# A decoder layer on eight cores: loads, masks, waits and the cross spread in another order, and the low parts of the up weights on GpSimd

## The edit

The up weights' load is issued ahead of the second shift row. The bf16 masks are cast by GpSimd and not by VectorE. GpSimd adds the self output bias and makes the low part of the cross key weights earlier, and waits for VectorE's self spread of both tiles before it splits more weights. It makes both low parts of the up weights between the second and the third cosine product, and both low parts of the down weights only after the cross spread of tile 0. ScalarE does `plain(1)` ahead of the up weights' high parts and the second down weights' high part later. VectorE does the cross spread of tile 0 ahead of a norm, a residual and statistics, and no low part of weights. TensorE does the second round of cross scores ahead of an input transpose.

```diff
--- before.py
+++ after.py
@@ -453,8 +453,8 @@
         shift_row(S, 0)
         load_late(1)
         load_ffn("wg")
+        load_ffn("wu")
         shift_row(S, 1)
-        load_ffn("wu")
         move_rows(C, 0, 1)
         load_ffn_down(0)
         load_rows(C, 0, 1)
@@ -482,6 +482,15 @@
                 nc.gpsimd.memset(values(L, t, b)[:, :, :, L.d:L.d + 1], 1.0).then_inc(s_vset, 1)
                 pool.wait_ge(s_vset, n + 2 + b)
 
+        def masks():
+
+            pool.wait_ge(s_pack, 16)
+            for mask, raw in ((mask_q, "mask_q"), (mask_k, "mask_k")):
+                nc.gpsimd.tensor_copy(mask[:].rearrange("p (h n) -> p h n", n=SEQ),
+                                      part[raw].rearrange("p (h n) -> p h n", h=1).to_broadcast([P, 512 // SEQ, SEQ]))\
+                    .then_inc(s_mask, 1)
+            nc.gpsimd.tensor_copy(ident_bf[:], ident).then_inc(s_mask, 1)
+
         def ctx_input(t):
             pool.wait_ge(s_ctx, 16)
             nc.gpsimd.tensor_copy(cx[t][0][:], ctx_raw[t]).then_inc(s_chi, 1)
@@ -526,18 +535,20 @@
         nc.gpsimd.memset(ones[:], 1.0).then_inc(s_ones, 1)
         zero_values(S, 0)
         zero_values(S, 1)
+        masks()
         ctx_input(0)
         ctx_input(1)
+        out_bias(S, 0)
+        out_bias(S, 1)
         cw.split_low(pool, nc.gpsimd, "wv")
+        cw.split_low(pool, nc.gpsimd, "wk")
         sw.split_low(pool, nc.gpsimd, "wo")
         for done in (*S.qkproj, S.vproj):
             pool.wait_ge(done, NT)
         waits_alone(pool)
         pool.dma_start(K3[C][C.SPLIT:C.ROWS_X].bitcast(F16), a["x_k_rows"].to_broadcast([1, NT, NG * TOK]))\
             .then_inc(C.const_rows, 16)
-        out_bias(S, 0)
-        out_bias(S, 1)
-        cw.split_low(pool, nc.gpsimd, "wk")
+        pool.wait_ge(S.spread[1], NT * len(S.spreads(1)))
         cw.split_low(pool, nc.gpsimd, "wq")
         cw.split_low(pool, nc.gpsimd, "wo")
         fw.split_low(pool, nc.gpsimd, "wg", 0)
@@ -547,13 +558,16 @@
         zero_values(C, 0)
         inverse_deviation(S, 0, 1)
         by_cos(1)
+        fw.split_low(pool, nc.gpsimd, "wu", 0)
         out_bias(C, 0)
+        fw.split_low(pool, nc.gpsimd, "wu", 1)
         zero_values(C, 1)
         by_cos(2)
+        inverse_deviation(S, 1, 0)
+        inverse_deviation(S, 1, 1)
+        pool.wait_ge(C.spread[1], len(C.spreads(1)))
         fw.split_low(pool, nc.gpsimd, "wd0")
-        inverse_deviation(S, 1, 0)
         fw.split_low(pool, nc.gpsimd, "wd1")
-        inverse_deviation(S, 1, 1)
         out_bias(C, 1)
         by_cos(3)
         inverse_deviation(C, 0, 0)
@@ -707,15 +721,15 @@
         cw.split_high(act, "wo")
         probs(S, 0, 0)
         probs(S, 0, 1)
-        fw.split_high(act, "wg", 0)
         probs(S, 0, 2)
         probs(S, 0, 3)
+        fw.split_high(act, "wg", 0)
         attn_high(S, 0, 0)
         fw.split_high(act, "wg", 1)
         plain(0)
         attn_high(S, 0, 1)
+        plain(1)
         fw.split_high(act, "wu", 0)
-        plain(1)
         fw.split_high(act, "wu", 1)
         probs(S, 1, 0)
         probs(S, 1, 1)
@@ -732,9 +746,9 @@
         attn_high(S, 1, 1)
         rot_high(2)
         rows_high(0)
-        fw.split_high(act, "wd1")
         spread_q(C, 0)
         input_high(S, 1)
+        fw.split_high(act, "wd1")
         plain(3)
         rot_high(3)
         rows_high(1)
@@ -827,6 +841,8 @@
 
         def spread_q(L, t):
             wait_q_rows(dve, L, t)
+            if L is S and t == 0:
+                dve.wait_ge(s_pack, 16)
             if L is C:
                 dve.wait_ge(S.xscore, S.STEPS * (t + 1))
                 fw.wait(dve, ("wg", "wu")[t])
@@ -929,15 +945,6 @@
             dve.wait_ge(f_act, n + 1)
             nc.vector.scalar_tensor_tensor(hid[n % 2], hid[n % 2], 0.5, ffn_banks(t, j)[1][:],
                                            ALU.mult, ALU.mult).then_inc(f_hid, 1)
-
-        def masks():
-
-            dve.wait_ge(s_pack, 16)
-            for mask, raw in ((mask_q, "mask_q"), (mask_k, "mask_k")):
-                nc.vector.tensor_copy(mask[:].rearrange("p (h n) -> p h n", n=SEQ),
-                                      part[raw].rearrange("p (h n) -> p h n", h=1).to_broadcast([P, 512 // SEQ, SEQ]))\
-                    .then_inc(s_mask, 1)
-            nc.vector.tensor_copy(ident_bf[:], ident).then_inc(s_mask, 1)
 
         def last_hidden_low():
             dve.wait_ge(f_hhi, NT * JOBS)
@@ -964,7 +971,6 @@
             nc.vector.tensor_scalar(cos, cos, -1.0, HALF_PI, ALU.mult, ALU.add).then_inc(step, 1)
 
         angles()
-        masks()
         low(0, 0, 0)
         low(0, 0, 1)
         third_copy(dve, nc.vector, S, 0, 0)
@@ -1019,15 +1025,14 @@
         rot_low(2)
         rows_low(0)
         third_copy(dve, nc.vector, C, 0, 0)
-        normed(S, 1, 0)
+        spread_q(C, 0)
         add_residual(S, 1, 1)
         statistics(S, 1, 1)
-        spread_q(C, 0)
+        maxima(C, 0, 0)
+        normed(S, 1, 0)
         normed(S, 1, 1)
-        maxima(C, 0, 0)
         maxima(C, 0, 1)
         input_low(S, 1)
-        fw.split_low(dve, nc.vector, "wu", 0)
         maxima(C, 0, 2)
         maxima(C, 0, 3)
         maxima(C, 0, 4)
@@ -1038,7 +1043,6 @@
         shifts(C, 0)
         by_sin(3)
         rotated(3)
-        fw.split_low(dve, nc.vector, "wu", 1)
         rot_low(3)
         rows_low(1)
         third_copy(dve, nc.vector, C, 1, 0)
@@ -1376,8 +1380,8 @@
         transpose_attn(S, 1, 1)
         project_out(S, 1, 1)
         max_scores(C, 0, 0)
+        max_scores(C, 0, 1)
         transpose_input(S, 1)
-        max_scores(C, 0, 1)
         max_scores(C, 0, 2)
         max_scores(C, 0, 3)
         project(1, 0)
```

## What the kernel has to compute

```python
x = layernorm(x + self_attention(x))            # 16 heads, causal, ALiBi, biases
x = layernorm(x + cross_attention(x, ctx, pos)) # 32 heads of 8, axial rotation of q and k by pos
x = layernorm(x + (silu(x @ w_gate.T) * (x @ w_up.T)) @ w_down.T)   # 256 -> 1024 -> 256
```

## Baseline

| what | value |
|---|---|
| median of 3 runs | 175.02 us (175.01 to 178.49) |
| profiled execution | 174.41 us |
| its span, slowest of 8 cores (core 5) | 172.9 us (others 167.7 to 172.2) |
| TensorE busy | 125.6 us, 73% |
| VectorE busy | 107.6 us, 62% |
| ScalarE busy | 69.6 us, 40% |
| GpSimd busy | 51.7 us, 30% |
| TensorE busy and granted clock, 35 to 40 us | 0.48 us, 0.50 |
| the same, 40 to 49 us | 8.85 us, 0.53 |
| the same, 54 to 59 us | 0.49 us, 0.97 |
| the same, 75 to 84 us | 1.50 us, 0.50 |
| the same, 84 to 95 us | 7.90 us, 0.50 |
| the same, 125 to 173 us | 41.13 us, 0.98 |

### Profiler output for the unedited kernel

The page is one execution under the profiler, slowest core; times in us unless marked ns, Lnnn a source line. Parts: engine busy times, 40 slices in busy tenths (PEclk is TensorE's granted clock), DMA queues, the critical chain, the costliest instruction groups (busy, mean ns, idle before and its releaser), DMA issues.

```text
span 172.9 us, 3648 instructions; the slowest of 8 cores (167.7 to 172.9 us)
## 1 busy us (share of the span) xinstructions
PE 125.6 (73%) x1212; PEld 103.8 (60%) x1212; DVE 107.6 (62%) x206; ACT 69.6 (40%) x112; POOL 51.7 (30%) x59
## 2 busy tenths in 40 slices
PE   1999979527984497330593279859999999999950
PEld 1678645314773366230492178547789999999940
DVE  0449989996267228888678864955344565357642
ACT  2268992620520565776110791314353421243100
POOL 6004040990237206567302000001101422234411
PEclk9999997555589789855555556995799999999998
DMA  4993402700007006461000000000000000000101
GB/s 126 193 319 109 121 6 71 299 0 0 4 0 246 0 5 165 135 199 47 0 4 0 4 4 0 6 6 4 0 4 0 0 4 0 0 0 6 61 0 63
DMA packets 4449, 9.54 MB, mean 55 GB/s; under 512 B 1138, under 2 KB 2290, under 8 KB 4163
## 3 DMA queue, kind: packets, MB, share of 16 engines
q1 hardware_dynamic: 4208, 9.13, 17.0%
q10 hardware_dynamic: 191, 0.18, 0.7%
q0 software_dynamic: 32, 0.01, 0.0%
HBM read 8.18 MB, written 1.08 MB: 54 GB/s over the span
## 4 chain that ended last, share of the span: by engine, by line
PE 52%; DVE 23%; issue 12%; ACT 5%; DMA 4%; DVEq 1%; POOLq 0%; SPq 0%; ACTq 0%
DVE q L834 7%; PE pv L1244 5%; DVE maxima L842 5%; PE max_scores L1111 4%; PE chain L1111 4%; PE max_scores L1112 4%; PE max_scores L1113 4%; PE chain L1113 3%; PE chain L1112 3%; PE chain L1128 3%; PE max_scores L1195 3%; DMA q<-in_f_wu 3%; PE scores L1225 3%; PE chain L1118 2%; DMA qkv_bias<-in_qkv_bias 1%
## 5 line engine op out<-in xcount | busy, mean ns | idle before, releaser
L515 POOL TENSOR_TENSOR rstd<-rstd,minus_half 128x1 f32<-128x1 f32 x12 | 8.0, 663 | 49.5 <-DVE rstd L897 49.5
L636 ACT ACTIVATE probs<-scores 128x512 f32<-128x512 f32 x24 | 13.8, 594 | 22.1 <-PE scores L1225 21.6
L1244 PE MATMUL pv<-values,probs 128*64 128x64 f32 x384 | 19.2, 270 | 3.8 <-ACT probs L636 3.8
L1244 PEld LDWEIGHTS pv<-values,probs 128*64 128x64 f32 x384 | 17.8, 182 | 5.6 <-issue 5.1
L842 DVE TENSOR_REDUCE maxima<-max_scores 128x8 f32<-128x512 f32 x23 | 15.2, 687 | 8.7 <-PE max_scores L1195 8.4
L834 DVE TENSOR_SCALAR q<-q_rows,small_inputs 96x2048 f16<-96x2048 f16 x10 | 15.4, 1592 | 0.5 <-DVE q_rows L351 0.2
L1195 PE MATMUL max_scores<-x_k,q 96*128 96x64 f16 x128 | 7.9, 223 | 9.3 <-DVE q L834 7.5
L521 POOL TENSOR_TENSOR attn_w_then_hidden<-s_k,attn_w_then_hidden 128x512 fp32r<-128x512 f32 x7 | 9.0, 1290 | 15.4 <-ACT attn_w_then_hidden L677 15.4
L1195 PEld LDWEIGHTS max_scores<-x_k,q 96*128 96x128 f16 x128 | 6.4, 117 | 11.0 <-issue 10.5
L1225 PE MATMUL scores<-q,x_k 97*64 97x256 f16 x64 | 8.0, 358 | 3.2 <-DMA q<-maxima_t 2.8
L677 ACT ACTIVATE attn_w_then_hidden<-s_k 128x512 fp32r<-128x512 f32 x8 | 5.0, 631 | 13.0 <-DVE s_k L930 13.0
(11 more groups left out here) (185 smaller groups left out, 378.9 us busy)
## 6 DMA issues: line engine op xcount, KB each, us to landing
probs<-in_late_w SPq DMA_DIRECT2D x2, 512.0 KB, 7.3
q<-in_f_wg SPq DMA_DIRECT2D x1, 1024.0 KB, 7.7
q<-in_f_wu SPq DMA_DIRECT2D x1, 1024.0 KB, 5.2
probs<-in_f_wd SPq DMA_DIRECT2D x2, 512.0 KB, 5.6
x_k<-in_x_T SPq DMA_DIRECT2D x2, 256.0 KB, 5.7
stream<-in_x_tok SPq DMA_DIRECT2D x1, 512.0 KB, 10.2
cos_sin<-cos_sin_table SPq DMA_DIRECT2D x1, 512.0 KB, 4.9
k_split_parts<-k SPq DMA_DIRECT2D x4, 128.0 KB
```

Of the source, the lines that this page charges most:

```text
L515: nc.gpsimd.tensor_tensor(rstd[:, t, pr:pr + 1], rstd[:, t, pr:pr + 1], minus_half[:], ALU.pow).then_inc(L.rstd, 1)
L636: nc.scalar.activation(PT[pr][:, bass.ts(x, 512)], psX[k % 2][:], ACT.Exp).then_inc(L.exp, 1)
L1244: last = nc.tensor.matmul(psO[pr][(h % 2) * SEQ:(h % 2 + 1) * SEQ, col:col + VW], PT[pr][:, bass.ts(h, SEQ)], vb(L, t)[:, pr, h * L.VS:h * ...
```

## On the chip

Change in run time: -5.0%.

The kernel takes 170.9 us as a median of four runs, beside 176.75 us for the kernel before. All four of these runs had two or four cores at a granted TensorE clock of 0.72 to 0.75, which makes those cores 3 to 5% longer, so every ratio here rests on runs without that, which for this kernel took 166.5 and 166.0 us. That ratio is 0.9498, 95% interval 0.9442 to 0.9555: 5.0% faster, about 8.8 us of 175.0. The forecast was 12.4 us.

A forecast was written before the change was run, and what follows sets the result against it. TensorE was taken to set the end, standing still three times between 35 and 84 us. Terms 4.7 + 4.8 + 3.2 - 0.9 - 0.9 + 1.5 = 12.4 us gave 162.6 us, range 159.5 to 167.0.

The forecast's parts named there:

- The first idle time: TensorE's 4.68 us wait on VectorE's self spread of the second tile: spread to take 1.4 us, 4.7 us to go.
- The second, on the copy of the cross keys: TensorE's 4.91 us wait on ScalarE's copy of the cross queries and keys, behind the up weights' high part: 4.8 us off.
- The low parts of the up weights on GpSimd: Two added GpSimd subtractions of 2.33 us; the second pushes the third cosine product and a value buffer back, costing 0.9 us.
- "fits": Claim that the first of two added GpSimd subtractions of 2.33 us fits; only the second was charged, 0.9 us.
- its way to lose the gain: VectorE's rotation work, slowed by GpSimd subtractions, becomes the limit, leaving the spread's 3.2 us: 171.8 us; within 2%, chance 0.04.
- The cross spread: TensorE's 7.50 us wait on the first tile's cross spread: done earlier and without GpSimd beside it, together 3.2 us gained.
- less 0.9 us: Statistics then stand before the first maximum, giving back 0.9 us net of the low part VectorE no longer makes.
- The clock: TensorE's granted clock, 0.50 to 0.53 after idle times, partly at the upper level with two gone: estimated 1.5 us gained.

## Afterwards

### Why the prediction was wrong: GpSimd's moved work was priced by GpSimd's time alone

The main cause of the gain is that TensorE no longer stands still twice before the cross attention. GpSimd used to run its self output bias and four low parts beside VectorE's second self spread, whose two instructions took 8.3 to 9.3 us on seven of the eight cores and 1.41 us on the eighth, where GpSimd happened to start after them; that core had the shortest span, 167.7 us. And the second copy of the cross keys used to stand behind weights whose load was issued late. With GpSimd's self part alone changed, the span fell from 170.8 to 164.4 us; with the order of the load and the copy alone changed, the kernel took 167.51 us beside 175.08 us, ratio 0.9571 (0.9507 to 0.9634). By the self scores of tile 1 the changed kernel is 11.2 us ahead.

The main cause of the shortfall is that GpSimd's moved subtractions meet VectorE in two new places, the rotation and the norms of tile 1. With the up weights' low parts back on VectorE and the down weights' behind the norms, the kernel took 160.98 us beside 174.46 us, ratio 0.9264 (0.9122 to 0.9406), where the change as it is has 0.9498 (0.9442 to 0.9555). The forecast was 12.4 us faster; the change gave about 8.8 us, and 12.8 us with these two edits. The last agreement is partly luck, as the terms below show.

- **The first idle time, forecast 4.7 us, came out in size but not by the cause given.** TensorE begins the maxima of tile 1 4.9 us earlier, and the self spread takes 1.41 us. The forecast credited GpSimd's wait for the spread. Without the wait the spread still takes 1.41 us on five cores and 2.42 us on three, and the kernel takes 166.33 us, where the changed kernel took 166.0 and 166.5 us. The bias and the low part that were moved ahead clear the space by themselves; whether the wait alone would do it was not tested.
- **The second, on the copy of the cross keys, forecast 4.8 us, was too small.** From the transposed maxima to the self scores a core took 10.0 us in the median (9.2 to 12.4 us; the profiled core 9.55 us) and takes 4.4 us in the changed kernel and with this part alone: 5.6 us.
- **The low parts of the up weights on GpSimd, forecast 0.9 us, cost 2.8 us up to the last output projection and 2.7 us of span.** The step that failed is that the first of the two subtractions "fits", a count of GpSimd's free time alone. GpSimd did have it free, but VectorE's sine product, sum and key low part beside the subtractions took 1.73, 1.15 and 1.32 us, where they take 0.69, 0.68 and 0.68 us with the subtractions on VectorE. From the self scores to the last output projection a core takes 17.4 us, and 14.7 us with the subtractions on VectorE. Of the difference, 1.8 us lie in the part where these three operations are what TensorE waits for. The other 1.0 us lies where ScalarE's placing of the values waited 1.97 us for GpSimd's buffer and TensorE was in part at the lower clock, so the 0.9 us that was counted for GpSimd's queue may be about right. The forecast had the slowed VectorE as its way to lose the gain, and left it out of the sum.
- **The cross spread, forecast 3.2 us less 0.9 us, came out as 4.5 us and then lost 4.2 us by the transpose of tile 1.** The parts named in the forecast, 2.1 and 0.94 us, add up to 3.0 and not 3.2 us. The spread alone did better because its three instructions took 3.7 to 4.2 us on six of the eight cores before, where the forecast read 3.04 us on the profiled core; they take 2.07 us in the changed kernel. What was missed is that the first low part of the down weights, which now starts as soon as the spread and the last inverse deviation are done, meets the two norms of tile 1. They took 2.89 us on every core, and 0.73 us once GpSimd waited for them, with the transpose 2.1 us earlier. The lead grew by 1.0 us from the last output projection to the cross scores, and by 2.7 us with GpSimd waiting for the norms, beside the 2.3 us forecast.
- **The clock, forecast 1.5 us, gave 0.5 us at most where it rose.** No row gives that term. From 40 to 49 us the median granted clock rose from 0.75 to 1.00, and the stretch from the self maxima of tile 1 to their transpose takes 8.5 us instead of 9.0 us. From 59 to 75 us, partly with other work, it is 0.53 where it was 0.82. From the cross scores to the end a core takes 74.1 us in the changed kernel, 74.4 us in the one before and 73.4 us with both edits.

By stages, as differences of medians over the cores: 4.9 us at the self maxima, 6.3 us up to the self scores (5.6 us of it in the second idle time), 3.1 us lost in the rotation, 4.5 us won at the cross spread, 4.2 us lost at the transpose, and 0.5 us found again after that, give the measured 8.9 us of span.

The range of 159.5 to 167.0 us holds the 166.0 and 166.5 us on which the ratio rests, near its upper edge. The median of 170.9 us lies outside it, with two or four cores at a granted clock of 0.72 to 0.75, for which the forecast had no term.

On the collisions the Trainium skill, SBUF — State Buffer, section "Who interferes with whom", says that VectorE and GpSimd get in each other's way when VectorE runs a copy, a cast or a scalar operation in a two-port mode, where one side blocks fully and does not share, or when VectorE has two SBUF inputs while GpSimd reads SBUF. The traces agree that both kinds of operation are held up: the spread (a scalar operation) at 8.3 to 9.3 us instead of 1.41 us, and the sine product (two inputs) at 1.73 us instead of 0.69 us. In which mode the spread ran, no trace shows.

### What to carry to other kernels

When work is moved onto an idle engine, look at what its neighbour does in the same window and price the neighbour's slowdown too: here two subtractions of 2.3 us each, in free time of GpSimd, stretched three VectorE operations by 2.15 us in the chain that TensorE waited for. A row that is several times as long as its twin in the same trace is a sign of such a collision, and the timeline of the other engines shows what ran beside it. The first question about a new order is which such pair it will create. Read a row on all cores before it becomes a term: the profiled core's 3.04 us for the cross spread was 4.1 us in the median.

### What the runs showed of the hardware that was not expected

- VectorE's spread was held through a whole chain of GpSimd instructions. On core 5 of the kernel before, six of them ran back to back from 30.67 to 39.13 us and the spread, begun at 30.76 us, ended at 39.68 us. In the changed kernel without GpSimd's wait for the spread, a GpSimd subtraction began 0.1 to 0.2 us after the spread on three cores: it and the next took 1.66 to 1.75 us each instead of 1.25 us, and the spread 2.4 us instead of 1.41 us, so there both lost a little.
- Not all VectorE work is slowed. Beside the first down weights' low part two norms took 2.89 us instead of 0.73 us, while two maxima begun at 78.01 us, beside the second low part begun at 78.38 us (core 5 of the changed kernel), took 1.28 us together, as they did in the kernel before with GpSimd idle. The self bias work, 2.94 us long on that core, lengthened the first self spread to 2.31 us.
- A gain of 2.1 us on TensorE's path, from the down weights' low part behind the norms, came with a lower granted clock later on (0.84 instead of 0.94 from 95 to 110 us), and only 0.7 us of it was left at the end. With the up weights' low parts on VectorE as well, the clock was 1.00 and 1.8 us of it stayed (159.2 to 157.4 us). The kernel with the latter edit alone also had a median of 1.00 there.
